# Dealing the side work of an attention phase anew over the sixteen units of a turn

## The edit

It moves work between units, without adding or removing any. In units of the turn, before to after:

| work | TensorE | follow-up on ScalarE or the vector engine |
|---|---|---|
| `weigh` of groups 0, 1, 2 | 5, 9, 13 to 6, 11, 14 | copy of the first half of the outputs (ACT) 10 to 12 |
| `weigh` of group 3, in the next turn | 1 to 2 | copy of the second half (ACT) 2 to 3 |
| `turn_max`, second half | 2 to 1 | unchanged, 2 |
| queries turned, second half | unchanged, 0 | copy (DVE) 1 to 2 |
| gate product | 8 to 7 | tanh (ACT) 8 to 7, product (DVE) 9 to 10 |
| keys and queries turned, first half | 8 to 9 | low part (DVE) 6 to 7, copies (ACT and DVE) 8 to 9 |
| `turn_max`, first half | 10 to 11 | copy (ACT) 10 to 11 |
| output projection | 11 to 12 | sum into `Y` (DVE) 11 to 12 |
| outputs turned, first half | 13 to 14 | normalising (DVE) 13 to 14, now behind the statistics |

In unit 6, ScalarE's copy of `onT` also goes ahead of that of `qrow`; in unit 2 `weigh` stands ahead of the turn of `xn`.

```diff
@@ -966,2 +966,3 @@
     LAST = P - 1
+    WEIGH_SLOTS = (6, 11, 14)
     PB = 8
@@ -1142,7 +1143,7 @@
                         turn_rows(1)
-                    if b == 1 and prev:
-                        weigh(t - 1, 1 - par, NG - 1)
-                    if b == 2 and cur:
+                    if b == 1 and cur:
                         after(pe, s["on_ready"], 2 * (t - 1) + 1 if prev else 0)
                         turn_max(t, 1)
+                    if b == 2 and prev:
+                        weigh(t - 1, 1 - par, NG - 1)
                     if b == 2 and pre:
@@ -1172,6 +1173,6 @@
                         m.then_inc(s["on_turned"], 1)
-                    if b == 8 and prev:
+                    if b == 7 and prev:
                         pe.wait_ge(s["onT_ready"], t)
                         pe.matmul(pC[:, 0:seq], wgate[:], onT[:], start=True, stop=True).then_inc(s["gate_done"], 1)
-                    if b == 8 and pre:
+                    if b == 9 and pre:
                         pe.wait_ge(s["qlo_ready"], t + 3)
@@ -1179,3 +1180,3 @@
                         turn_rows(0)
-                    if b == 10 and nxt:
+                    if b == 11 and nxt:
                         if prev:
@@ -1185,3 +1186,3 @@
                         turn_max(t + 1, 0)
-                    if b == 11 and prev:
+                    if b == 12 and prev:
                         pe.wait_ge(s["og_ready"], t)
@@ -1196,3 +1197,3 @@
                         m.then_inc(s["attn_done"], 1)
-                    if b == 13 and cur:
+                    if b == 14 and cur:
                         if nxt:
@@ -1202,4 +1203,4 @@
                         turn_av(t, 0)
-                    if cur and b in (HG + 1, 2 * HG + 1, 3 * HG + 1):
-                        weigh(t, par, b // HG - 1)
+                    if cur and b in WEIGH_SLOTS:
+                        weigh(t, par, WEIGH_SLOTS.index(b))
 
@@ -1239,3 +1240,3 @@
                         act.copy(xT[:], pA[:, 0, 0:seq]).then_inc(s["xT_ready"], 1)
-                    if b == 2 and prev:
+                    if b == 3 and prev:
                         act.wait_ge(s["av_done"], H * t)
@@ -1253,5 +1254,2 @@
                         act.copy(vnew[:], pA[:, :, VC:VC + D]).then_inc(s["v_ready"], 1)
-                    if b == 6 and pre:
-                        act.wait_ge(s["qs_ready"], t + 3)
-                        act.copy(twice(qrow, 2), qs[:].rearrange("p r (h a) d -> p (r h) a d", a=1).to_broadcast([P, R * H, 2, HD])).then_inc(s["qhi_ready"], 1)
                     if b == 6 and prev:
@@ -1260,9 +1258,12 @@
                         act.copy(onT[:], pC[:, 0:seq]).then_inc(s["onT_ready"], 1)
-                    if b == 8 and pre:
-                        act.wait_ge(s["kq_turned"], 2 * (t + 2) + 1)
-                        act.copy(kT[par][:, 0:NG // 2, :], pA[:, 0, :]).then_inc(s["kT_ready"], 1)
-                    if b == 8 and prev:
+                    if b == 6 and pre:
+                        act.wait_ge(s["qs_ready"], t + 3)
+                        act.copy(twice(qrow, 2), qs[:].rearrange("p r (h a) d -> p (r h) a d", a=1).to_broadcast([P, R * H, 2, HD])).then_inc(s["qhi_ready"], 1)
+                    if b == 7 and prev:
                         act.wait_ge(s["gate_done"], t)
                         act.activation(tg[:], pC[:, 0:seq], ACT.Tanh, bias=gb[:], scale=0.5).then_inc(s["tg_ready"], 1)
-                    if b == 10 and nxt:
+                    if b == 9 and pre:
+                        act.wait_ge(s["kq_turned"], 2 * (t + 2) + 1)
+                        act.copy(kT[par][:, 0:NG // 2, :], pA[:, 0, :]).then_inc(s["kT_ready"], 1)
+                    if b == 11 and nxt:
                         act.wait_ge(s["nmax_turned"], 2 * (t + 1) + 1)
@@ -1270,3 +1271,3 @@
                         act.copy(mrow[0][:], pC[0:HH, 0:seq]).then_inc(s["mrow_ready"], 1)
-                    if b == 10 and cur:
+                    if b == 12 and cur:
                         act.wait_ge(s["av_done"], H * t + HH)
@@ -1329,3 +1330,3 @@
                         m.then_inc(s["xn_ready"], 1)
-                    if b == 1 and nxt:
+                    if b == 2 and nxt:
                         queries_turned(t + 1, 1)
@@ -1341,8 +1342,8 @@
                             krow[:, :, :, 0:HD]).then_inc(s["klo_ready"], 1)
-                    if b == 6 and pre:
+                    if b == 7 and pre:
                         v.wait_ge(s["qhi_ready"], t + 3)
                         low(qrow[:, :, :, HD:2 * HD], qs[:], qrow[:, :, :, 0:HD]).then_inc(s["qlo_ready"], 1)
-                    if b == 8 and pre:
+                    if b == 9 and pre:
                         queries_turned(t + 2, 0)
-                    if b == 9 and prev:
+                    if b == 10 and prev:
                         v.wait_ge(s["tg_ready"], t)
@@ -1355,4 +1356,2 @@
                                         Y[:, bass.ds((t - 1) * R, R), 0:D], ALU.add).then_inc(s["y_written"], 1)
-                    if b == 13 and cur:
-                        normalise(t, 0)
                     if b == 14 and prev:
@@ -1362,2 +1361,4 @@
                             v.bn_stats(K.stats[:, (t - 1) * R + r, :], Y[:, (t - 1) * R + r, 0:D])
+                    if b == 14 and cur:
+                        normalise(t, 0)
 
```

More of the change, by code:

```diff
@@ L1260, in body @@
                         act.copy(onT[:], pC[:, 0:seq]).then_inc(s["onT_ready"], 1)
-                    if b == 8 and pre:
+                    if b == 6 and pre:
+                        act.wait_ge(s["qs_ready"], t + 3)
+                        act.copy(twice(qrow, 2), qs[:].rearrange("p r (h a) d -> p (r h) a d", a=1).to_broadcast([P, R * H, 2, HD])).then_inc(s["qhi_ready"], 1)
+                    if b == 7 and prev:
+                        act.wait_ge(s["gate_done"], t)
+                        act.activation(tg[:], pC[:, 0:seq], ACT.Tanh, bias=gb[:], scale=0.5).then_inc(s["tg_ready"], 1)
+                    if b == 9 and pre:
                         act.wait_ge(s["kq_turned"], 2 * (t + 2) + 1)
                         act.copy(kT[par][:, 0:NG // 2, :], pA[:, 0, :]).then_inc(s["kT_ready"], 1)
-                    if b == 8 and prev:
-                        act.wait_ge(s["gate_done"], t)
-                        act.activation(tg[:], pC[:, 0:seq], ACT.Tanh, bias=gb[:], scale=0.5).then_inc(s["tg_ready"], 1)
-                    if b == 10 and nxt:
+                    if b == 11 and nxt:
                         act.wait_ge(s["nmax_turned"], 2 * (t + 1) + 1)
```

## The computation

```python
q = (src @ q_w).reshape(b, s, h, hd).transpose(0, 2, 1, 3)      # k, v alike
scores = jnp.einsum('bhqd,bhkd->bhqk', q, k) / np.float32(np.sqrt(hd))
scale = jax.nn.sigmoid(jnp.einsum('bhsd,hd->bhs', q, scale_w)) * 2.0
aw = jax.nn.softmax(scores * scale[..., None], axis=-1)
out = jnp.einsum('bhqk,bhkd->bhqd', aw, v).transpose(0, 2, 1, 3).reshape(b, s, d)
gate = jax.nn.sigmoid(out @ gate_w + gate_b)
attn = out * gate @ out_w
```

## The kernel as it stood

| | |
|---|---|
| time, median of 3 | 3754.32 us (3753.2 to 3756.99) |
| the profiled execution | 3755.86 us, span 3753.5 us |
| TensorE matmul busy | 3186.0 us, 85% |
| vector engine busy | 2736.9 us, 73% |
| ScalarE busy | 1810.0 us, 48% |
| score maxima of the first of the two phases (g1a) | from 1506.5 to 2114.6 us |
| 1700 to 2000 us within it | TensorE 99% busy, vector engine 79%, ScalarE 71%; granted clock 1.00 |

### One profiled run, no edit

How to read it: one execution, slowest core, us unless ns; L and a number is a source line. 1 busy time by engine, 2 the same in 40 slices (tenths; PEclk the granted TensorE clock), 3 DMA queues, 4 the chain that set the end, 5 groups by cost and what they waited for, 6 DMA issues and landing times. The chain is left out here.

```text
span 3753.5 us, 65889 instructions
## 1 busy us (share of the span) xinstructions
PE 3186.0 (85%) x18091; PEld 2247.6 (60%) x18091; DVE 2736.9 (73%) x7413; ACT 1810.0 (48%) x3859; POOL 463.3 (12%) x600
## 2 busy tenths in 40 slices
PE   4999999898999997899999748826669999995591
PEld 3666666555666665677777545525447777764361
DVE  5777777666777776777777566869967777777386
ACT  2333433353333332577777625543337777773363
POOL 0000000000000000000000062400010000004341
PEclk8999999898999998999999858868879999995695
DMA  4334333002333332111100112120001100001223
GB/s 126 114 108 117 108 113 114 19 0 92 114 112 115 108 115 77 23 22 22 22 21 21 34 50 57 48 52 0 0 20 23 22 21 21 21 18 50 58 59 105
DMA packets 192133, 219.73 MB, mean 59 GB/s; under 512 B 36394, under 2 KB 118002, under 8 KB 191986
## 3 DMA queue, kind: packets, MB, share of 16 engines
q1 hardware_dynamic: 177058, 197.36, 18.6%
q0 software_dynamic: 12800, 19.31, 1.6%
q10 hardware_dynamic: 2128, 1.37, 0.2%
HBM read 165.53 MB, written 26.15 MB: 51 GB/s over the span
## 5 line engine op out<-in xcount | busy, mean ns | idle before, releaser
L467 ACT ACTIVATE silu_f<-pg_f 128x512 f32<-128x512 f32 x512 | 306.4, 598 | 727.3 <-PE pg_f L402 726.7
L493 DVE TENSOR_TENSOR gated_f<-silu_f,pu_f 128x512 f32<-128x512 f32 x512 | 350.9, 685 | 278.1 <-PE pu_f L402 197.3
L451 PE MATMUL po_f<-hid_f,wd 128*128 128x512 f32 x1024 | 523.7, 593 | 1.0 <-DVE hid_f L501 0.8
L1299 DVE TENSOR_REDUCE nmax_g2a<-p_g2a 128x2 f32<-128x512 f32 x512 | 343.8, 688 | 88.0 <-PE p_g2a L1087 83.6
L1299 DVE TENSOR_REDUCE nmax_g1a<-p_g1a 128x2 f32<-128x512 f32 x512 | 343.7, 688 | 86.0 <-PE p_g1a L1087 81.7
L501 DVE TENSOR_TENSOR hid_f<-gated_f,wide_f 128x512 f32<-128x512 f32 x512 | 354.4, 692 | 42.5 <-DVE biased_f L550 7.7
L400 PE MATMUL pg_f<-xTh_f,wgh 128*128 128x512 f32 x512 | 367.9, 719 | 0.0
L1228 ACT ACTIVATE probs_g2a<-p_g2a 128x512 f32<-128x512 f32 x512 | 292.8, 598 | 129.6 <-PE p_g2a L1077 125.8
L1228 ACT ACTIVATE probs_g1a<-p_g1a 128x512 f32<-128x512 f32 x512 | 292.6, 598 | 127.2 <-PE p_g1a L1077 123.4
L1077 PE MATMUL p_g2a<-qD_g2a,kT_g2a 128*128 128x512 f32 x512 | 243.1, 476 | 6.2 <-ACT probs_g2a L1228 1.1
L1077 PE MATMUL p_g1a<-qD_g1a,kT_g1a 128*128 128x512 f32 x512 | 242.4, 474 | 5.8 <-ACT probs_g1a L1228 1.4
(11 more groups left out here) (507 smaller groups left out, 6684.7 us busy)
## 6 DMA issues: line engine op xcount, KB each, us to landing
wide_f<-wrow_f SPq DMA_DIRECT2D x1024, 128.0 KB
qD_g1a<-qT_g1a SPq DMA_DIRECT2D x256, 48.0 KB
qD_g2a<-qT_g2a SPq DMA_DIRECT2D x256, 48.0 KB
xb_g1e<-moe_sorted SPq DMA_DIRECT2D x72, 66.0 KB, 1.9
xb_g2e<-moe_sorted SPq DMA_DIRECT2D x72, 66.0 KB, 1.8
yg_g1e<-moe_result SPq DMA_DIRECT2D x8, 520.0 KB, 3.9
yg_g2e<-moe_result SPq DMA_DIRECT2D x8, 520.0 KB, 3.9
out_dram<-X SPq DMA_DIRECT2D x1, 4096.0 KB, 15.9
```

The source lines that it names most:

```text
L451: pe.matmul(po[:], K.wd[:, p, :], hid[p % HB][:], start=(p == 0), stop=(p == pairs - 1)).then_inc(s["down_done"], 1)
L467: act.activation(silu[p % 2][:], pg[p % 2][:], ACT.Silu).then_inc(s["silu_done"], 1)
L493: v.tensor_tensor(gated[p % 2][:], silu[p % 2][:], pu[p % 2][:], ALU.mult).then_inc(s["gated_done"], 1)
L1299: v.tensor_reduce(nmax[:, :, h], p1[h % 2][:], AX.X, ALU.max, negate=True).then_inc(s["nmax_done"], 1)
```

## A guess before measuring

TensorE was taken to bound the attention turns, with waits for its partners left to win. Winning 0.5 us in each of 64 turns, 32 us, took 3754 to 3722 us, range 3688 to 3754.

## Timing with the edit

Change in run time: -1.6%.

| | before | after |
|---|---|---|
| time, median | 3755.47 us (3753.2 to 3756.99) | 3695.34 us (3692.47 to 3699.47) |
| ratio, 95% interval | | 0.9841 (0.9824 to 0.9858) |
| the profiled execution's span | 3753.5 us | 3694.1 us |
| ScalarE idle ahead of its exponentials, page of the profile, first and second phase | 127.2, 129.6 us | 87.3, 88.3 us |

The kernel is 60 us, 1.6%, faster. Both attention phases give half of it each. The granted clock from 1700 to 2000 us is 1.00 in both kernels. These are the maximum's matmuls of the first phase in the two traces, before and then after: median and extremes in ns, then first and last start.

The account below looks back on a forecast made before the run.

Parts of the forecast that it names:

- What bounds the phase: Attention phases, turn of 19.09 us: TensorE, nearly always busy, bounds it; what is left are waits between it and its two partners.
- The term that was mis-sized: TensorE's waits for exponentials ahead of score weight loads, 1.2 us a turn: 0.5 us a turn won, 32 us over 64 turns.
- issue: TensorE's waits ahead of score weight loads, 14.8 us or 0.9 us a turn, mostly following a `weigh`: said to stay.
- the case that nearly all of the 1.2 us goes: Attention turns: nearly all of TensorE's 1.2 us a turn of waits for exponentials vanishes, giving 3690 us.
- Heavy units beside light ones: Attention turns: with heavy units set beside light ones, ScalarE and the vector engine, 71% and 79% busy, should keep up through two buffers.
- The danger that was named: Query copies one unit later, 3.1 us of DMA issues behind each: TensorE might net 0.4 us more wait a turn, about 3780 us.
- The later copy of the outputs: Attention turns: alternative source of the same feared net 0.4 us more TensorE wait a turn, about 3780 us.

## Looking back

### Why the direction and the mechanism were right and the size too small

**The main cause.** In the attention phases TensorE runs its matmuls in program order, and each turn of 19.14 us in the kernel before held 1.07 us more than the same work takes in the new order, 18.07 us. Most of that was time in which what TensorE needed next was still with ScalarE or the vector engine. With the exponential and the maximum taken of half their elements, and TensorE's work and order left as they were, the old order took 18.48 us a turn and the new one 18.08. So 0.66 of the 1.07 us hung on these two instructions, and the new order leaves nothing of that kind. The other 0.41 us did not: about 0.16 of it is in unit 8, where a side copy held the gate, and 0.23 in units 0 and 13, where no run tells a wait from a cost of TensorE's order by itself.

64 turns of 1.07 us would be 68 us; 60 were measured. In the first phase 28 turns were full ones, one of the new ones among them was 1 us too long (see below), and the last three took 46.10 us instead of 45.03.

**What bounds the phase: right.** The prediction said that TensorE bounds the turn and that its waits for its partners are what can be won. Priced by the changed kernel, the losses before were in unit 8 (2.02 us against 0.56 + 0.38 + 0.71 = 1.65), unit 12 (0.82 against 0.56), unit 0 (1.46 against 1.27), unit 13 (2.11 against 2.00) and unit 15 (0.66 against 0.58): together 1.0 of the 1.07 us.

**The term that was mis-sized.** The prediction took 0.5 us a turn as won, less than half of the 1.2 us that TensorE's score weight loads waited for exponentials by the profile (19.0 us in 15.7 turns), and so 32 us; the median of 3695.34 us means 60 us, 0.94 a turn. The guess was not too low for the waits that it priced. Of the 1.2 us, 0.81 were tails of a `weigh` (31 waits of 0.41 us, in which its matmuls still stream), and they stayed. Ahead of score loads 0.40 us for exponentials and 0.13 us under the label "issue" went, together 0.53 us a turn. That this is close to 0.5 is luck, as the share of the tails was guessed and not counted. The rest of the "issue" row was tails and stayed, as predicted. The time is also near the 3690 us that the prediction gave for the case that nearly all of the 1.2 us goes, but it did not come about in that way.

**The losses that the sum left out.** The other 0.54 of the 1.07 us lies where the sum had no term. It priced only waits ahead of a score product; others stand inside a unit. This is unit 8 of the kernel before:

```profile
1800.50 0.61 ACT L1256 CAST qrow_g1a<-qs_g1a 128x512 fp32r<-128x512 f32 x1
...
1801.00 0.30 PEld L1087 LDWEIGHTS p_g1a<-kT_g1a,qD_g1a 127*128 127x128 f32 x2
1801.01 0.38 ACT L1260 COPY onT_g1a<-pC_g1a 128x256 f32<-128x256 f32 x1
...
1801.15 0.42 DVE L1293 TENSOR_TENSOR qrow_g1a<-qs_g1a,qrow_g1a 128x256 f32<-128x256 f32 x1 [0.20 <-ACT qrow_g1a L1256]
...
1801.44 0.30 PEld L1175 LDWEIGHTS pC_g1a<-onT_g1a,wgate_g1a 128*128 128x128 f32 x2
1801.44 0.70 PE L1175 MATMUL pC_g1a<-onT_g1a,wgate_g1a 128*128 128x256 f32 x2
...
1801.76 0.14 PEld L1097 LDWEIGHTS pA_g1a<-ident,krow_g1a 128*128 128x128 f32 x1
```

The gate product needs `onT`, whose copy ends at 1801.39, 0.05 us before the weights are loaded, while the loads ahead of them end at 1801.30. A gap of 0.14 us is too short for a row in the table of waits. It costs more than its length, too: load and matmul of the gate start together at 1801.44, where after the change the load starts 0.11 us ahead of its matmul. The low part of `qrow`, which the row turns need, is there at 1801.57 and holds nothing: their load starts at 1801.76. After the change, `onT` is copied first and the row turns come two units behind the gate:

```profile
1804.45 0.43 ACT L1258 COPY onT_g1a<-pC_g1a 128x256 f32<-128x256 f32 x1
...
1805.57 0.31 PEld L1176 LDWEIGHTS pC_g1a<-onT_g1a,wgate_g1a 128*128 128x128 f32 x2
...
1805.68 0.60 PE L1176 MATMUL pC_g1a<-onT_g1a,wgate_g1a 128*128 128x256 f32 x2
...
1806.49 0.42 DVE L1294 TENSOR_TENSOR qrow_g1a<-qs_g1a,qrow_g1a 128x256 f32<-128x256 f32 x1
...
1807.07 0.27 PE L1098 MATMUL pA_g1a<-ident,krow_g1a 128*128 128x128 f32 x1
```

Now `onT` is ready 0.8 us ahead of the gate's matmul and the low part 0.16 us ahead of the row turns' first. The Trainium skill, page "TensorE: Matmul & The Clock Gate", section "Architectural detail: the array is 16× 32×32, not 1× 128×128", says that ScalarE and the vector engine work strictly first in, first out, and that TensorE can pull weight loads ahead of running matmuls. The trace agrees for ScalarE: before, the turn of `on` was done at 1800.43, yet its copy began at 1801.01, behind that of `qrow`. It agrees for TensorE too: after the change the gate's load starts at 1805.57, while the matmuls ahead of it run until 1805.84.

**Waits of the kind that was priced.** In the kernel before ScalarE did two copies between two exponentials in unit 10, and TensorE, in its light units 10 to 12, ran up against the second exponential; the last row is a shorter wait of the same kind at the end of unit 15:

```profile
1805.48 0.36 ACT L1270 CAST mrow_g1a<-pC_g1a 8x256 fp32r<-8x256 f32 x1
...
1805.75 0.57 ACT L1274 COPY av_g1a<-pav_g1a 128x512 f32<-128x512 f32 x1
...
1806.22 1.77 ACT L1228 ACTIVATE probs_g1a<-p_g1a 128x512 f32<-128x512 f32 x3
...
1806.86 0.19 PEld L1077 LDWEIGHTS p_g1a<-qD_g1a,kT_g1a 128*128 128x128 f32 x1 [0.31 <-ACT probs_g1a L1228]
...
1810.16 0.19 PEld L1077 LDWEIGHTS p_g1a<-qD_g1a,kT_g1a 128*128 128x128 f32 x1 [0.19 <-ACT probs_g1a L1228]
```

**"Heavy units beside light ones": only half the story.** The prediction held that spacing the heavy blocks is what helps. Moving the four `weigh` blocks alone, with the copies of their outputs, in the old kernel made it slower, 3770.07 us (ratio 1.0035), and putting them alone back in the new one lost everything, 3764.03 us (1.0018). A `weigh` is 1.08 us of TensorE work during which a side result can be copied; in these runs it helped where it stood between the making of that result and its use. With just the last group's `weigh` in its new unit and the other three back, the kernel took 3735.89 us: this one place, between the vector engine's copy of the queries and the projection, gives 28 of the 69 us that lie between 3764.03 and 3695.34. The moved `weigh` blocks with one turn of outputs moved behind its copy took 3747.97 us instead of 3770.07.

**The danger that was named** came once in each phase, in its third full turn. The prediction feared that the query copies, which start their DMAs later in a shorter turn, would make TensorE wait. From 1700 to 2000 us no wait of TensorE for `qD` is on record in the changed kernel. Over the whole first phase they grew from 14.0 us in 4 waits, all while the pipeline fills, to 17.8 in 8. One of these made the third full turn 19.12 us long instead of 18.07, and in the second phase a wait of 1.01 us made it 19.35:

```profile
1597.57 0.50 PE L1088 MATMUL p_g1a<-kT_g1a,qD_g1a 127*128 127x256 f32 x2 [0.78 <-DMA qD_g1a<-qT_g1a]
```

The later copy of the outputs, the other half of that danger, did cost 0.55 us a turn when only the `weigh` blocks and these copies were moved, and nothing once the turn of the outputs was moved too.

What stays open: the 41 us between 3735.89 us, with three `weigh` blocks back, and 3695.34 were not divided among the three by a run. In the trace the units 7, 9 and 12 carry 0.25 + 0.20 + 0.26 = 0.71 us of the turn, as much as the whole difference of 18.77 and 18.07 us. For unit 7 the waits of that kernel show why: without a `weigh` in unit 6 the gate's load waits 0.22 us in each turn for the copy of `onT`.

```profile
PEld pC_g1a L1176 <- ACT onT_g1a L1258: 3.5, 16, 0.2
```

### What to carry to other kernels

Where one engine bounds a software pipeline and works in program order, list for each side result when it is made, who copies it, and when it is used, and put the engine's large independent blocks into those gaps; a block moved without its chain can cost as much as the whole arrangement gains. Price the possible gain by the length of equal steps, the shortest time in which the same work appears elsewhere in the trace, and not by the rows of waits alone: here 25.5 of their 33.8 us were tails of a block, and they left out what was lost inside a step. Halving the partners' instructions tells how much of the surplus hangs on them, and whether anything of that kind is left to win.

### What the runs showed of the hardware

The exponential of 128x512 took 598 ns on average and that of 128x256 387 ns; the maximum took 688 and 423 ns. As an estimate from these, 256 columns cost 211 and 265 ns, and what remains when they are taken off again is 176 and 158 ns an instruction, a fixed share of over a quarter at 512 columns on ScalarE.
